# A two-layer relational graph network with graph attention on one core: attention weights in PSUM, scalars from the rows before the norm, node rows stored partition first

## The edit

- The exponentials go to PSUM: ACT writes them to bank 1 or 3 in turn instead of to an SBUF buffer of four, and DVE reads them there for `woh`. To make room, the turned one-hots have bank 0 alone (before 0 and 1 in turn) and the picked scalars bank 2 alone (before 2 and 3), and three waits are tighter by one or two batches.
- The attention scalars are made from the rows ahead of the norm, with weights centred by one more 64x64 product, while DVE computes the norm; they are scaled by the reciprocal deviation as they are copied, in two operations' pairs instead of thirteen. The sum after layer 2 is made in two halves; the norm loses one small operation.
- `node_rows` and `source_parts` are laid out partition first (row 49p+b instead of 128b+p), so that a partition's 49 rows are one run of the store. The gather's indices get two more DVE operations, the load of `source_parts` is in 8 transfers instead of one, and that of the residual in 24 instead of 20.

```diff
         sco = wbuf[:, a0 + 256:a0 + 512].rearrange("p (k u h) -> p k u h", k=4, h=H)
-        att = wbuf[:, a0 + 512:a0 + 768].rearrange("p (k u h) -> p k u h", k=4, h=H)
         woh = ohw.rearrange("p (k u n h) -> p k u n h", k=2, u=GB, h=H)
...
-        def picked(k):
-            return bank(2 + k % 2, GB * HP)
+        def picked():
+            return bank(2, GB * HP)
+
+        def attention(k):
+            return bank((1, 3)[k % 2], GB * H).rearrange("p (u h) -> p u h", h=H)
...
         NA = len(GA)
+        HALVES = (range(0, 24), range(24, NB))
+        SCALED = (range(0, 32), range(32, NB))
+
+        def scalars(b, n):
+            return bank(2 if b < 32 else 7)[:, b % 32 * 2 * H:(b % 32 + n) * 2 * H]
         alphaT = [ohw[0:D, 512 * k:512 * k + 512] for k in range(2)]
...
             sp.dma_start(mrg[:, :, :], merge.rearrange("(c q) o -> q c o", q=P)).then_inc(attention_weights_loaded, 16)
+            sp.dma_start(centring[:, :], consts[0:D, C_CEN:C_END]).then_inc(attention_weights_loaded, 16)
             sp.wait_ge(fill_written, 1)
...
-            sp.wait_ge(alpha_copied, NA)
-            sp.dma_start(node_rows.rearrange("(b p) f -> p b f", p=P), x2).then_inc(node_rows_stored, 16)
+            sp.wait_ge(alpha_copied, 2)
+            sp.dma_start(node_rows.rearrange("(p b) f -> p b f", b=NB), x2).then_inc(node_rows_stored, 16)
             sp.wait_ge(parts_ready, 1)
-            sp.dma_start(source_parts.rearrange("(b p) f -> p b f", p=P), asrcb).then_inc(parts_stored, 16)
+            sp.dma_start(source_parts.rearrange("(p b) f -> p b f", b=NB), asrcb).then_inc(parts_stored, 16)
             sp.wait_ge(parts_stored, 16)
-            sp.dma_start(srcb.rearrange("n (b f) -> n b f", f=HP), source_parts.rearrange("(b n) f -> n b f", n=WIN)).then_inc(parts_loaded, 16)
+            sv = source_parts.rearrange("(q n b) f -> q n b f", q=8, n=WIN)
+            for q in range(8):
+                sp.dma_start(srcb.rearrange("n (b q f) -> n q b f", q=8, f=HP)[:, q, :, :], sv[q]).then_inc(parts_loaded, 16)
             sp.wait_ge(residual_blank, 1)
-            rows = node_rows[0:(NG - 1) * 2 * P, :].rearrange("(g q r n) f -> q n g r f", q=8, r=2, n=WIN)
-            rest = node_rows[(NG - 1) * 2 * P:NB * P, :].rearrange("(q r n) f -> q n r f", r=2, n=WIN)
+            nv = node_rows.rearrange("(q r n b) f -> q r n b f", q=4, r=2, n=WIN)
             xv = x2w[:, 0:NG * 2 * D].rearrange("p (g r f) -> p g r f", r=2, f=D)
...
                 for r in range(2):
-                    sp.dma_start(xv[q * WIN:q * WIN + WIN, 0:NG - 1, r, :], rows[q, :, :, r, 0:D]).then_inc(residual_loaded, 16)
+                    sp.dma_start(xv[q * WIN:q * WIN + WIN, 0:NG - 1, r, :], nv[q % 4, r, :, q // 4:2 * (NG - 1):2, 0:D]).then_inc(residual_loaded, 16)
             for q in range(4):
-                sp.dma_start(xv[q * WIN:q * WIN + WIN, NG - 1, :, :], rest[q, :, :, 0:D]).then_inc(residual_loaded, 16)
+                for r in range(2):
+                    sp.dma_start(xv[q * WIN:q * WIN + WIN, NG - 1, r, :], nv[q, r, :, NB - 1, 0:D]).then_inc(residual_loaded, 16)
...
                 blocks_in(WEIGHTS - 1)
-                V.tensor_scalar(dst_word, type_words.bitcast(I32), (1 << SPLIT) - 1, None, ALU.bitwise_and).then_inc(source_parts_ready, 1)
+                link(V.tensor_scalar(dst_word, type_words.bitcast(I32), (1 << SPLIT) - 1, None, ALU.bitwise_and))
+                link(V.tensor_scalar(cols_x.bitcast(I32), dst_word, 7, None, ALU.arith_shift_right))
+                yield 2 * CB
+                link(V.tensor_scalar(dst_word, dst_word, P - 1, None, ALU.bitwise_and))
+                V.scalar_tensor_tensor(dst_word, dst_word, float(NB), cols_x.bitcast(I32), ALU.mult, ALU.add).then_inc(source_parts_ready, 1)
                 dve.wait_ge(source_parts_ready, 2)
...
                     weigh_group(dve, 1, i * 2 + h, h)
-            layer_end(1)
+            dve.wait_ge(groups_summed[1], NK1)
...
                 link(V.tensor_reduce(stat[:, 0, 0:n], y, AX.X, ALU.add))
-                link(V.tensor_scalar(stat[:, 0, 0:n], stat[:, 0, 0:n], 1.0 / D, None, ALU.mult))
-                link(V.tensor_tensor(y, y, stat[:, 0, 0:n, None].to_broadcast([P, n, D]), ALU.subtract))
+                link(V.scalar_tensor_tensor(y, stat[:, 0, 0:n, None].to_broadcast([P, n, D]), -1.0 / D, y, ALU.mult, ALU.add))
                 link(V.tensor_tensor(scratch, y, y, ALU.mult))
...
-            link(V.scalar_tensor_tensor(xs, hs, 0.0, xs, ALU.max, ALU.add))
+            for blocks in HALVES:
+                part = slice(blocks[0], blocks[-1] + 1)
+                link(V.tensor_tensor(hs[:, part, :], ps[:, 0:NB * D].rearrange("p (b f) -> p b f", f=D)[:, part, :], hs[:, part, :], ALU.add))
+                V.scalar_tensor_tensor(xs[:, part, :], hs[:, part, :], 0.0, xs[:, part, :], ALU.max, ALU.add).then_inc(x1_ready, 1)
+            dve.wait_ge(x1_ready, 2)
+            y1 = ring[:, 0:NB * D].rearrange("p (b f) -> p b f", f=D)
+            link(V.tensor_reduce(stat[:, 0, 0:NB], xs, AX.X, ALU.add))
+            link(V.scalar_tensor_tensor(y1, stat[:, 0, 0:NB, None].to_broadcast([P, NB, D]), -1.0 / D, xs, ALU.mult, ALU.add))
+            link(V.tensor_tensor(hs, y1, y1, ALU.mult))
+            link(V.tensor_reduce(stat[:, 1, 0:NB], hs, AX.X, ALU.add))
+            V.tensor_scalar(stat[:, 1, 0:NB], stat[:, 1, 0:NB], 1.0 / D, EPS, ALU.mult, ALU.add).then_inc(variance_ready[0], 1)
             V.memset(x2[:, :, D:D + 1], 1.0)
-            normed(0, xs, x2[:, :, 0:D], ring[:, 0:NB * D].rearrange("p (b f) -> p b f", f=D), NB).then_inc(x1_ready, 1)
-            for g, blocks in enumerate(GA):
-                n = len(blocks)
-                z = bank(6 + g % 2, n * 2 * H).rearrange("p (b h) -> p b h", h=2 * H)
-                dve.wait_ge(alpha_product, g + 1)
-                V.tensor_copy(x2[:, blocks[0]:blocks[0] + n, D + 1:RW], z[:, :, H:2 * H])
-                V.tensor_copy(asrc[:, blocks[0]:blocks[0] + n, :], z[:, :, 0:H]).then_inc(alpha_copied, 1)
-
-
-            dve.wait_ge(alpha_copied, NA)
+            dve.wait_ge(deviation_ready[0], 1)
+            link(V.reciprocal(stat[:, 3, 0:NB], stat[:, 2, 0:NB]))
+            V.tensor_tensor(x2[:, :, 0:D], y1, stat[:, 3, 0:NB, None].to_broadcast([P, NB, D]), ALU.mult)
+            for k, blocks in enumerate(SCALED):
+                n, part = len(blocks), slice(blocks[0], blocks[-1] + 1)
+                z = scalars(blocks[0], n).rearrange("p (b h) -> p b h", h=2 * H)
+                scale = stat[:, 3, part, None].to_broadcast([P, n, H])
+                dve.wait_ge(alpha_product, len([1 for g in GA if g[0] <= blocks[-1]]))
+                V.tensor_tensor(x2[:, part, D + 1:RW], z[:, :, H:2 * H], scale, ALU.mult)
+                V.tensor_tensor(asrc[:, part, :], z[:, :, 0:H], scale, ALU.mult).then_inc(alpha_copied, 1)
+
+
+            dve.wait_ge(alpha_copied, 2)
             link(V.tensor_copy(asrcb[:, :, 0:H], asrc))
...
                         V.tensor_tensor(woh[:, g % 2, :, :, :], oh[:, g, :, :, None].to_broadcast([P, GB, WIN, H]),
-                                        att[:, g, :, None, :].to_broadcast([P, GB, WIN, H]), ALU.mult).then_inc(weights_made, 1)
+                                        attention(u - 2)[:, :, None, :].to_broadcast([P, GB, WIN, H]), ALU.mult).then_inc(weights_made, 1)
                     if there(i, u - 1, GU, NK):
...
                         wait(dve, att_ready, i * GU + (u - 4))
-                        V.tensor_reduce(sco[:, g, :, :], picked(g).rearrange("p (k c h) -> p k h c", c=PARTS, h=H),
+                        V.tensor_reduce(sco[:, g, :, :], picked().rearrange("p (k c h) -> p k h c", c=PARTS, h=H),
                                         AX.X, ALU.add).then_inc(score_steps, 1)
...
             nc.scalar.copy(wm[:, :, :].rearrange("p c f -> p (c f)"), bank(7, 4 * D))
+            nc.scalar.copy(wa[:, :], bank(7)[0:D, 4 * D:4 * D + 2 * H]).then_inc(merge_copied, 1)
+            act.wait_ge(scalars_centred, 1)
             nc.scalar.copy(wa[:, :], bank(7)[0:D, 4 * D:4 * D + 2 * H]).then_inc(merge_copied, 1)
...
             nc.scalar.copy(dst_of, dst_word).then_inc(edge_words_copied, 1)
-            act.wait_ge(variance_ready[0], 1)
-            nc.scalar.activation(stat[:, 2, 0:NB], stat[:, 1, 0:NB], ACT.Sqrt).then_inc(deviation_ready[0], 1)
-
             for g, blocks in enumerate(GA):
+                if g == 6:
+                    act.wait_ge(variance_ready[0], 1)
+                    nc.scalar.activation(stat[:, 2, 0:NB], stat[:, 1, 0:NB], ACT.Sqrt).then_inc(deviation_ready[0], 1)
                 wait(act, alpha_product, g - 1)
                 act.wait_ge(alpha_rows_turned, g + 1)
-                nc.scalar.copy(alphaT[g % 2][:, 0:len(blocks) * P], bank(4 + g % 2, len(blocks) * P, D)).then_inc(alpha_rows_back, 1)
+                nc.scalar.copy(alphaT[g % 2][:, 0:len(blocks) * P], bank(g % 2, len(blocks) * P, D)).then_inc(alpha_rows_back, 1)
...
```

(46 more changed lines are left out.)

## The computation

```python
def _rgcn_layer(x, src, dst, edge_type, W, Wl):          # twice
    xw = jnp.einsum('nd,rdh->rnh', x, W)
    msg = xw[edge_type, src]
    key = dst.astype(jnp.int32) * r + edge_type
    cnt = jax.ops.segment_sum(jnp.ones(key.shape, x.dtype), key, num_segments=n * r)
    norm = 1.0 / jnp.maximum(cnt[key], 1.0)
    agg = jax.ops.segment_sum(msg * norm[:, None], dst, num_segments=n)
    return jax.nn.relu(agg + x @ Wl)
...
def _gat_forward(atom_features, edges, W, a, merge_kernel):
    h = jnp.einsum('nf,hfu->nhu', atom_features, W)
    alpha_src = jnp.einsum('nhu,hu->nh', h, a_src)
    alpha_dst = jnp.einsum('nhu,hu->nh', h, a_dst)
    scores = jax.nn.leaky_relu(alpha_src[src] + alpha_dst[dst], NEG_SLOPE)
    att = jnp.exp(jnp.clip(scores, -2.0, 2.0))
    att_sum = jax.ops.segment_sum(att, src, num_segments=N)
    msgs = h[dst] * (att / att_sum[src])[:, :, None]
    out = jax.ops.segment_sum(msgs, src, num_segments=N)
    return jax.nn.leaky_relu(out.reshape(N, -1) @ merge_kernel, NEG_SLOPE)
...
x = _layernorm(x + two_rgcn_layers(x))
x = _layernorm(x + _gat_forward(x, edge_index_t, ...))
```

## Baseline

| | before |
|---|---|
| time, median of 3 | 7464.53 us (7458.25 to 7464.55) |
| the profiled execution | 7480.61 us, span 7478.8 us |
| busy share of the span | PE 49%, PEld 42%, DVE 44%, ACT 12%, POOL 67% |
| chain of waits, by engine | POOL 46%, issue 21%, DMA 18%, PE 6%, DVE 5% |
| granted clock of PE, 5500 to 7100 us | 0.50 (1.2 GHz) |
| POOL's first and last gather of the attention | 5130.4 and 7346.6 us |
| last batch sum of PE (L1451) in the chain of waits | 7354.17 us |
| stores of the message table, 1056 KB | 4.0 us from issue to landing (median) |

### One profiled run, no edit

How to read it: one execution, slowest core, us unless ns; L and a number is a source line. 1 busy time by engine, 2 the same in 40 slices (tenths; PEclk the granted TensorE clock), 3 DMA queues, 4 the chain that set the end, 5 groups by cost and what they waited for, 6 DMA issues and landing times.

```text
span 7478.8 us, 90716 instructions
## 1 busy us (share of the span) xinstructions
PE 3636.8 (49%) x18697; PEld 3125.7 (42%) x18698; DVE 3289.6 (44%) x10487; ACT 906.3 (12%) x2063; POOL 5028.9 (67%) x5477
## 2 busy tenths in 40 slices
PE   6773444444333369333333333334555555555555
PEld 4443333333333345333333333333555555555555
DVE  7984444555222234222222222224555555555555
ACT  5540000000000036000000000001111111111112
POOL 0018777777777730777777777774777777777772
PEclk9775555555555579555555555555555555555556
DMA  6450111111111159111111111114111111111112
GB/s 245 188 198 22 24 25 25 25 24 25 26 26 26 26 190 391 26 26 26 26 26 26 26 26 26 26 23 36 29 29 28 28 28 28 28 28 28 29 28 18
DMA packets 239488, 399.56 MB, mean 53 GB/s; under 512 B 133279, under 2 KB 135021, under 8 KB 214052
## 3 DMA queue, kind: packets, MB, share of 16 engines
q0 software_dynamic: 155648, 167.22, 10.6%
q1 hardware_dynamic: 81944, 223.43, 8.6%
q10 hardware_dynamic: 1548, 5.42, 0.2%
HBM read 183.22 MB, written 212.52 MB: 53 GB/s over the span
## 4 chain that ended last, share of the span: by engine, by line
POOL 46%; issue 21%; DMA 18%; PE 6%; DVE 5%; POOLq 2%; SPq 1%; ACT 1%; DVEq 0%; ACTq 0%
POOL ring L529 29%; POOL ring L1506 16%; DMA ring<-message_table,arena 11%; DMA ring<-node_rows,wbuf 5%; PE ps L437 4%; DVE arena L710 2%; DVE arena L711 2%; POOLq L523 2%; DMA message_table<-arena 1%; POOLq L1500 1%; PE ps L1479 1%; ACT arena L397 0%; POOL tick L1504 0%; DMA source_parts<-ohr 0%; PE ps L1428 0%
## 5 line engine op out<-in xcount | busy, mean ns | idle before, releaser
L529 POOL DMA_INDIRECT ring<-message_table,arena x3232 | 3180.3, 984 | 923.2 <-issue 755.9
L555 PE MATMUL ps<-ring,ohr 128*128 x6656 | 1526.8, 424 | 2571.8 <-SPq L538 2564.6
L555 PEld LDWEIGHTS ps<-ring,ohr 128*128 128x128 f32 x6656 | 1450.9, 330 | 2655.7 <-issue 2655.7
L543 DVE TENSOR_SCALAR ohr<-cst,arena 128x128 f32<-128x128 f32 x3328 | 909.4, 368 | 2857.3 <-PE ps L555 2856.8
L1506 POOL DMA_INDIRECT ring<-node_rows,wbuf x1632 | 1675.9, 1027 | 465.8 <-issue 387.0
L1451 PE MATMUL ps<-ring,ohr 128*128 x4032 | 925.2, 421 | 94.4 <-DVE ohr L1149 94.4
L1451 PEld LDWEIGHTS ps<-ring,ohr 128*128 128x128 f32 x4032 | 878.9, 330 | 163.5 <-issue 163.5
L1442 PE MATMUL ps<-identb,wbuf 128*16 128x128 bf16 x2016 | 257.2, 308 | 891.3 <-DVE wbuf L1141 891.3
L1177 DVE TENSOR_TENSOR arena<-arena,ps 128x65 f32 x2016 | 449.3, 223 | 487.4 <-issue 232.4
L527 POOL TENSOR_TENSOR tick<-tick 1x1 f32<-1x1 f32 x404 | 92.4, 229 | 832.1 <-DMA message_table<-arena 825.4
L437 PE MATMUL ps<-wbuf,xrT 64*128 64x352 f32 x2352 | 561.5, 545 | 18.4 <-ACT arena L397 17.2
(11 more groups left out here) (224 smaller groups left out, 1736.4 us busy)
## 6 DMA issues: line engine op xcount, KB each, us to landing
message_table<-arena SPq DMA_DIRECT2D x74, 1056.0 KB, 4.0
message_table<-arena SPq DMA_DIRECT2D x74, 1024.0 KB, 4.0
ring<-message_table,arena POOLq DMA_INDIRECT x3232, 2.4
ring<-node_rows,wbuf POOLq DMA_INDIRECT x1632, 2.4
message_table<-x2w SPq DMA_DIRECT2D x24, 1056.0 KB, 5.1
message_table<-ohr SPq DMA_DIRECT2D x24, 1024.0 KB, 5.4
wbuf<-in_L_gnn_W SPq DMA_DIRECT2D x4, 1040.0 KB, 10.3
node_rows<-x2w SPq DMA_DIRECT2D x1, 1788.5 KB, 22.8
```

Of the source, the lines that this page charges most:

```text
L529: nc.gpsimd.indirect_dma_start(ring[:, t % RB * D:t % RB * D + D], None, table, bass.IndirectOffsetOnAxis(ap=idx1[:, t:t + 1], axis=0),).t ...
L543: ins = nc.vector.tensor_scalar(ohr[:, h * GB + k, :], iota, rel[:, bass.ds(j * GB + k, 1)], weight[:, bass.ds(j * GB + k, 1)], ALU.is_equ ...
L555: ins = pe.matmul(ps[:, bass.ds(bins[k], D)], ohr[:, h * GB + k, :], ring[:, bass.ds(slots[k], D)], start=False, stop=False, skip_group_ch ...
```

## Timing with the edit

The edit saved 1.9% of the run time.

| | before | after |
|---|---|---|
| time, median | 7463.17 us (7458.25 to 7464.55) | 7323.78 us (7322.04 to 7326.63) |
| ratio | 1 | 0.9814, 95% interval 0.9801 to 0.9827 |
| the profiled execution, span | 7478.8 us | 7324.8 us |

The kernel is 139 us faster.

What follows compares the result with a forecast made beforehand. The prediction took POOL's gathers to bound the attention. Gathers 130 us, ticks about 10 and an earlier start of some 46 made 186; less 25 for the DVE limit and single banks, about 160: 7305 us, range 7265 to 7375.

Steps and rivals of the forecast that it cites:

- The main cause: In the attention, DVE's product of two SBUF operands delays POOL's gathers; with the exponentials in PSUM that excess should go.
- The stall's size: In the attention, 0.08 us less for each of 1632 gathers, 130 us; the ticks add about 10.
- The start of the attention: Ahead of the attention, scalars beside the norm hide about 32 us, the store takes 15 less; POOL starts some 46 sooner.
- What the DVE limit takes back: In the attention loop, DVE begins to bind and POOL sometimes waits on the full ring; 25 us off, single banks included.
- The single banks cost little: In the attention loop, scores must precede the next pick, but PE's sum lies between; cost within the shared 25 us.
- The rival: In the attention loop, single banks chain DVE, ACT and PE: over 9 us a batch, ending near 7500 us; slower: 0.04.

## Looking back

### Why the prediction was right in its cause and short by one term

**The main cause.** Most of the gain comes from gathers that no longer wait for a DVE operation. Before, a gather of the attention took 1.027 us in the mean and 0.95 undisturbed. Of the 737 gathers that began between 5400 and 6400 us 97 took over 1.02 us; 96 of these began under DVE's product of one-hots and exponentials, and one 0.15 us before it. The 279 that began while DVE made its adds from PSUM had a mean of 0.947 us. With the exponentials in PSUM the mean was 0.946 us, and 132 us of POOL's time (1675.9 less 1544.0) were gone. With only the exponentials put back into SBUF the mean rose to 1.020 us and the time by 88.5 us, from 7323.8 to 7412.3. The Trainium skill's page "SBUF — State Buffer" (Who interferes with whom) says that a DVE instruction with two SBUF inputs contends with a GpSimd instruction that reads SBUF; by that rule the trace agrees, as the gather takes its row numbers from SBUF and one operand's move to PSUM ended the stall.

**The stall's size: right for the gathers, half for the ticks.** The forecast took 130 us off the gathers and 10 off the ticks, the small POOL operations ahead of each eight gathers. The traces show 132 us less gather time and 21 us less tick time: before, 27 of the 204 ticks began under the product and took up to 1.26 us, where a tick alone takes 0.18. From first tick to last gather it is 147 us less, with 15 us of waits on the full ring already taken off. The trace of before is a long execution of its kernel (7480.6 us against a median of 7463.2), so some of the excess over the forecast is that of one execution.

**The start of the attention: right in both parts.** Forecast 32 us by making the scalars beside the norm and 15 by the store with one run a partition, 46 in all. From the end of layer 2's sums to the first tick the trace shows 49.5 us less. PE begins the scalars 3.6 us after those sums where it began 36.3 us after them, 32.7 less, and needs 34.4 us for them in both kernels. The store landed in 5.8 us, not near 8, where it took 22.8: 17 us less; with the loop's change alone, and the rows in their old order, it took 22.0 us. The norm could hide wholly, since PE's thirteen groups of scalars, 2.8 us apart, now set the end of this stretch. With only the exponentials put back into SBUF, the kernel was 53 us faster than before.

**What the DVE limit takes back: too small.** This is the step that missed. The forecast saw DVE's products 8.36 us apart against the 8.2 us that POOL needs for a batch's tiles, and took off 25 us for the limit and the single banks together. Over 252 batches that difference is 0.16 x 252 = 40 us, so the forecast's own figures asked for more than was taken off. Measured: with 0.26 us of DVE work a batch left out, the kernel was 50.6 us faster and the gathers bound again. In the changed kernel the last product came 48 us after the last gather (6 before) and POOL waited 14.6 us for a full ring. That 40 lies near 51 is in part luck, as 8.36 us was a look at single batches: the changed kernel's products are 8.08 us apart within DVE's loop body of twelve batches and 11.0 us apart where the body begins anew, and only both together, 8.33 us in the mean, exceed the 8.17 us that the gathers need for a batch. 186 less 51 is 135 us, and 139 were measured, so with this term at its size the sum nearly stands. A loop that DVE bounds gains by DVE's start and not by POOL's: its first product came 57 us sooner (5109.0 us against 5165.7), the first tick 48, which fits the few microseconds that are left.

**The single banks cost little: right for the picked scalars.** The forecast let PE's sum hide the wait of each pick for the scores before it. Two banks for the picked scalars, with one left for the exponentials, gave 7322.95 us against 7323.78. DVE finishes the scores while PE still sums, 1.3 us before the next pick starts (median of 252), and DVE waited for a pick only twice, 4.3 us in all. No run gave the turned one-hots their second bank back.

**The rival did not come.** The forecast's way to the slow side was a loop chained by the single banks to over 9 us a batch, from 8.8; it runs at 8.33 us, where it ran at 8.71 (7352.7 less 5165.7, over 251).

### What to carry to other kernels

Where POOL issues indirect transfers that bind a stage, look in the timeline for the longest of them and for what DVE did when they began; a long DVE operation with two SBUF operands can be freed by putting the smaller one into PSUM, at the same DVE time (here 1.214 us against 1.219). When the first limit falls, price the second one by its mean over all repetitions, loop heads included, and not by one look: here a mean of 8.33 us against a supply of about 8.2 us a batch decided how much of the gain arrived. A store whose rows are one run a partition, and small products made beside a norm instead of after it, pay in full when an engine waits for them.

### What the runs showed that was not expected

**POOL's own work blocks one kind of DVE operation and not another.** The kernel before, timeline between layer 2 and the attention:

```profile
5036.21 21.33 POOL L1493 MEMSET arena<- 128x25480 f32 x1 [7.77 <-PE ps L555]
5039.64 3.42 DVE L1103 SCALAR_TENSOR_TENSOR xh<-xh 128x3136 f32<-128x3136 f32 x1
...
5046.56 11.02 DVE L1094 TENSOR_SCALAR stat<-stat 128x49 f32<-128x49 f32 x1
```

A scale of 49 columns took 11.02 us and ended at 5057.58, with POOL's memset, which ends at 5057.54. The change dropped that operation, and the one of this kind that is left took 0.39 us, ending with the memset too (5059.1); in the kernel before, with no memset beside it, it took 0.19 us. Under the same memset a DVE operation of two SBUF operands was not held up:

```profile
5037.76 21.33 POOL L1524 MEMSET arena<- 128x25480 f32 x1 [7.75 <-PE ps L557]
...
5048.37 3.43 DVE L1126 SCALAR_TENSOR_TENSOR ring<-stat,xh 128x3136 f32<-128x3136 f32 x1
```

The Trainium skill's page "SBUF — State Buffer" (Who interferes with whom) makes that difference: two SBUF inputs meet only a GpSimd instruction that reads SBUF, while `tensor_scalar` can enter a mode that takes the port pair which GpSimd shares. Both rows agree; that this `tensor_scalar` ran in such a mode, no run shows. The DVE time this freed lay in the same stretch but not at its end, as PE's scalars end it now.

**Short operations do no harm.** In the kernel before, the 86 gathers that began under the score adds between 5400 and 6400 us (two SBUF operands, 8 columns, 0.17 us each) had a mean of 0.947 us and none took over 0.963, as undisturbed ones; only the 1.22 us product stood out.

**The stalls make the time vary.** With the product reading two SBUF operands the time spread over 15 us with the exponentials put back (7401.5 to 7417.0) and 20 us before (7458.3 to 7478.5); in the four kernels without the stalls it spread over 2 to 5 us. How many gathers begin under a product depends on how the two loops happen to stand against each other. That this is the cause of the spread is argued, not shown.
